# Single-column products between the gate, up and down products of the first expert layer

**Profile.** One profiled execution on the slowest core, in us unless ns is written; L12 is line 12 of the kernel. 1 busy time (PEld: TensorE's weight loads), 2 busy tenths in 40 slices (PEclk: granted clock), 3 DMA queues, 4 the chain that ended last, 5 costly groups with the idle time before them and its releaser, 6 DMA issues.

```text
span 874.0 us, 18696 instructions; the slowest of 8 cores (864.0 to 874.0 us)
## 1 busy us (share of the span) xinstructions
PE 783.4 (90%) x7247; PEld 525.5 (60%) x7254; DVE 587.8 (67%) x1200; ACT 527.4 (60%) x965; POOL 387.3 (44%) x480
## 2 busy tenths in 40 slices
PE   7799898699999898989998989899788999979998
PEld 5574384356565565655565656565466788744477
DVE  2849555688878887887888788878553543357532
ACT  1535322477777777877777777777643665346443
POOL 3425304766757575666666566657431201100000
PEclk9999997999999999999999999999988999999999
DMA  7400000121113212111222042102232002200000
GB/s 216 147 2 0 1 1 0 37 74 56 26 42 94 55 26 80 56 56 49 56 67 63 32 100 66 26 25 68 63 117 97 1 1 97 97 0 2 1 1 7
DMA packets 21555, 43.81 MB, mean 50 GB/s; under 512 B 7677, under 2 KB 10844, under 8 KB 20060
## 3 DMA queue, kind: packets, MB, share of 16 engines
q1 hardware_dynamic: 21468, 42.62, 16.8%
HBM read 31.47 MB, written 0.13 MB: 36 GB/s over the span
## 4 chain that ended last, share of the span: by engine, by line
PE 54%; DVE 20%; issue 9%; ACT 8%; POOL 7%; SPq 1%; DMA 1%; POOLq 0%; DVEq 0%; ACTq 0%
PE PS L1009 7%; DVE ARENA L1181 6%; PE PS L1497 5%; PE PS L1508 4%; PE PS L988 4%; PE PS L161 4%; POOL ARENA L1259 3%; PE PS L971 2%; PE PS L1045 2%; DVE ARENA L1184 2%; PE PS L129 2%; PE PS L1046 2%; PE PS L517 2%; PE PS L522 2%; POOL ARENA L1252 2%
## 5 line engine op out<-in xcount | busy, mean ns | idle before, releaser
L1252 POOL TENSOR_TENSOR ARENA<-ARENA 128x256 f32<-128x256 f32 x192 | 135.6, 731 | 88.3 <-DVE ARENA L1181 88.2
L1009 PE MATMUL PS<-WQKV,Y 128*128 128x512 f32 x288 | 152.5, 632 | 9.9 <-DVE ARENA L1181 5.5
L145 POOL TENSOR_TENSOR LN_R<-LN_S,NHALF 128x2 f32<-128x2 f32 (+1 forms) x32 | 22.1, 698 | 258.6 <-DVE LN_S L140 258.6
L1181 DVE TENSOR_TENSOR ARENA<-PS,ARENA 128x1024 f32<-128x1024 f32 x96 | 117.1, 1220 | 8.8 <-ACT ARENA L1103 8.2
L1239 POOL TENSOR_TENSOR ARENA<-ARENA 128x384 f32<-128x384 f32 x96 | 78.5, 829 | 64.6 <-DVE ARENA L1148 64.6
L1259 POOL TENSOR_TENSOR ARENA<-ARENA 128x512 f32<-128x512 f32 x96 | 98.5, 1053 | 1.9 <-ACT ARENA L1096 0.3
L1103 ACT ACTIVATE ARENA<-PS 128x512 f32<-128x512 f32 x96 | 57.3, 597 | 63.3 <-PE PS L1009 63.3
L1009 PEld LDWEIGHTS PS<-WQKV,Y 128*128 128x128 f32 x288 | 46.9, 190 | 49.9 <-DVE ARENA L1181 22.5
L1065 ACT ACTIVATE ARENA<-PS 128x512 f32<-128x512 f32 x96 | 57.6, 600 | 24.5 <-PE PS L971 24.5
L1018 PE MATMUL PS<-IDF,ARENA 128*128 128x128 f32 x384 | 58.3, 285 | 12.7 <-ACT ARENA L1117 8.2
L1528 ACT ACTIVATE ARENA<-PS,M_B 128x256 f32<-128x256 f32 x96 | 45.1, 474 | 35.0 <-PE PS L1497 34.8
(11 more groups left out here) (341 smaller groups left out, 1584.2 us busy)
## 6 DMA issues: line engine op xcount, KB each, us to landing
WQKV<-L1F_qkv SPq DMA_DIRECT2D x12, 768.0 KB, 4.9
MOEW<-MOEW SPq DMA_DIRECT2D x36, 256.0 KB, 3.4
MOEW<-L2F_w SPq DMA_DIRECT2D x4, 1024.0 KB, 6.7
MOEW<-L3F_w SPq DMA_DIRECT2D x4, 1024.0 KB, 6.1
WO<-L1F_wo SPq DMA_DIRECT2D x6, 512.0 KB
W<-L1F_w SPq DMA_DIRECT2D x6, 341.0 KB
MOEW<-MOEW SPq DMA_DIRECT2D x12, 128.0 KB, 3.2
MOEW<-L0F_g SPq DMA_DIRECT2D x1, 1024.0 KB, 6.4
```

Of the source, the lines that this page charges most:

```text
L1009: pe.matmul(PS[:, proj_bank(p), :], tokens(i % NS)[:, t * P:(t + 1) * P], W_QKV[:, g, q, :], start=True, stop=True).then_inc(p_proj, 1)
L1181: dve.tensor_tensor(L_T12[p % 2].rearrange("p k (h d) -> p k h d", h=8), raw, both, ALU.mult).then_inc(p_t12, 1)
L1252: ins = pool.tensor_tensor(qk[:, :, v, :], t1[:, :, v, :], t2[:, :, 1 - v, :], ALU.add)
```

**Starting point.**

- time, median of 3: 873.99 us (873.1 to 874.27)
- profiled execution, its own time: 875.8 us
- its span, slowest core (4): 874.0 us
- spans of the 8 cores: 864.0 to 874.0 us
- PE busy: 783.4 us (90%)
- PEld busy: 525.5 us (60%)
- DVE busy: 587.8 us (67%)
- ACT busy: 527.4 us (60%)
- POOL busy: 387.3 us (44%)
- mean granted TensorE clock, core 4: 0.974

**Computes.**

```python
def _L0_ffn_ref(x, gate_w, Wg, Wu, Wd):
    ...
    gating, index = jax.lax.top_k(affinity_T, K)
    ...
x = x + _L0_ffn_ref(_layernorm(x, axis=-1), L0_ffn_gate_w, L0_ffn_Wg, L0_ffn_Wu, L0_ffn_Wd)
```

**Patch.** A helper issues a product of the 128x128 centring matrix with its own first column into column 0 of a bank. It is called ahead of each gate product and each up product in the bank that this product then writes, and ahead of the first of each expert's two down products. The long products start a new accumulation and overwrite what it left. There are 16 + 16 + 8 = 40 calls.

```diff
@@ -486,10 +486,16 @@
+        def l0f_pace(pe, bank):
+
+            pe.matmul(PS[:, bank, 0:1], CENTER, CENTER[:, 0:1], start=True, stop=True)
+
         def l0f_down(pe, i):
             e, h = i // 2, i % 2
             if h == 0 and e >= 2:
                 pe.wait_ge(f_kept if e - 2 < NKEPT else f_scaled, e - 1)
+            if h == 0:
+                l0f_pace(pe, D_BANKS[e % 2])
             pe.wait_ge(f_mid, i + 1)
             pe.matmul(PS[:, D_BANKS[e % 2], :], E_D[:, e, h, :], F_H[i], start=h == 0, stop=h == 1).then_inc(f_down, 1)
 
@@ -514,11 +520,13 @@
                 e, h = i // 2, i % 2
                 if i >= 2:
                     pe.wait_ge(f_silu, i - 1)
+                l0f_pace(pe, 2 + i % 2)
                 pe.matmul(PS[:, 2 + i % 2, :], E_G[:, e, h, :], xn, start=True, stop=True)
                 for g in GATE_AT.get((i, 0), ()):
                     l0f_gate(pe, g)
                 if i >= 2:
                     pe.wait_ge(f_up, i - 1)
+                l0f_pace(pe, U_BANKS[i % 2])
                 pe.matmul(PS[:, U_BANKS[i % 2], :], E_U[:, e, h, :], xn, start=True, stop=True).then_inc(f_gu, 1)
```

**Estimate beforehand.** The prediction took TensorE's gate, up and down products to bound the first expert layer. Small products adding 7.9 us, less 1.0 us of returned clock, gave +6.9 us: 880.9 us, range 876.5 to 883.5 us.

**Effect.** The kernel now needs 1.2% more time.

The changed kernel took 883.11 us, median of 4 runs (880.71 to 884.41), beside 873.55 us for the kernel before, median of 4 (871.82 to 874.27). The ratio is 1.0122 with a 95% interval of 1.010 to 1.0144: slower, clear of the noise. On 874 us that is 10.7 us; the two medians by themselves lie 9.6 us apart, also within the interval. A second comparison, first among the experiments, gave 1.0065 (1.0045 to 1.0085). The profiled execution took 880.7 us, and its slowest core, core 7, spans 878.9 us.

A forecast was written before the change was run, and what follows sets the result against it.

The forecast's parts named there:

- 0.20 us: First expert layer, TensorE: each small f32 product costs two passes of about 0.10 us, paced by loads of weights.
- 7.9: First expert layer, TensorE's chain: 39 small products at 0.20 us each add 7.9 us.
- The other way that the prediction named: First expert layer: hidden loads cost 1.2 us, full clock returns 1.9 us: 873.3 us; chances: faster 0.06, within 0.2% 0.12.
- 39 of the 40 as paid in full: First expert layer: only the last down pair's small product is free, as the chain is then on ScalarE and GpSimd.
- 1.0 us back: First expert layer, 60 to 90 us: the thinner stream restores clock, about half of up to 1.9 us.
- +6.9 forecast: First expert layer: 7.9 us of small products less 1.0 us of returned clock, giving 880.9 us.

The follow-up runs named there:

- second comparison: The changed kernel run once more without further edits, beside the kernel before: 881.26 us, median of 10 runs, ratio 1.0065 (1.0045 to 1.0085).

**Why the time rose, and where the prediction was right and wrong.**

**The main cause.** The change made the kernel slower, by 1.22% (1.010 to 1.0144) in the first comparison and 0.65% (0.45 to 0.85%) in a second. Its 40 small f32 products stand on TensorE's chain in a layer that TensorE bounds, and 39 of them cost 0.22 us each, 8.5 us. The layer would take 46.3 us at a full clock and takes 54.8 us with them, on every core of both profiles. The clock that they restore gives back less than that: the layer before took 49.2 us on average over the cores in one profile and 49.1 us in another, so 2.8 to 2.9 us of lowered clock went away. The difference, +5.6 us, is the second comparison's +5.7 us. What the first comparison shows beyond that has no shown cause.

**What one small product costs.** The prediction said 0.20 us: two passes, each paced by its load of weights, because there is only one column to hide a load behind. The runs bear the mechanism out. With the small products doubled the layer grew by another 8.5 us. With bf16 ones, of one pass, it took 50.6 us, 4.3 us over the 46.3. The size was slightly low: 0.11 us for a pass and not 0.10, so 8.5 us and not 7.9. The other way that the prediction named, both loads hidden and 1.2 us in all, did not come about.

**What lies on the chain.** The prediction took 39 of the 40 as paid in full, the last one hidden behind ScalarE and GpSimd. The layer's growth with doubled products, 8.5 = 39 x 0.22, agrees.

**The clock.** The prediction allowed 1.0 us back, half of what the lowered clock cost on the slowest core before. All of it came back: the clock was 1.00 in the layer on all eight cores, in both profiles. On that core it was 48.2 - 46.3 = 1.9 us, on two others 5.2 us. That the thinner stream does this, and not chance, is seen from two runs. With only the 8 small products ahead of the down pairs kept, six cores had the lowered clock again and the time was that of the kernel before (0.9997, 0.998 to 1.0013). With all 39 in one block ahead of the long products, all eight had it.

**The step that failed.** The two errors inside the layer, +0.6 and -0.9 us, nearly cancel, which is luck: +6.6 us measured on the slowest core, +6.9 forecast. What failed is the step from there to the time. The sum 7.9 - 1.0 = 6.9 us was read from one core and added to the time of the kernel before as if the slowest of eight cores moved by just that, with everything behind the layer unchanged, and the range left 2.6 us above the sum for all else. The first comparison came out at +1.22% of 874 us, 10.7 us: 884.7 us on the scale of the time that the prediction started from, outside its range that ended at 883.5. The median itself, 883.11 us, lies just inside, but beside a kernel before of 873.55 us. The second comparison came out at 5.7 us, and there the step held: the mean of the eight cores rose by 5.9 us. The two intervals do not overlap, so about 4 us of the first comparison belong to something other than the layer, which took the same 54.8 us in the profile of either.

**Where those microseconds lie.** By the medians of the counted executions, the difference between the comparisons (9.6 and 5.7 us) comes from both kernels. The kernel before was about 2 us faster in the first comparison (873.55 us, 4 runs) than in the second (875.5 us, 19 executions), and in two later sets it took 874.9 and 875.4 us. The changed kernel was 2 us slower in the first (883.11 us, 4 runs) than in the second (881.15 us, 9 executions). That second part lies in the spread of the cores: in the first comparison the changed kernel's slowest core was 7.0 us above the mean of its eight (6.3 to 8.0 us in the four executions), in the second 4.2 us, and the kernel before was 4.4 us above it there. The mean of the eight was even lower in the first, 873.9 us beside 875.1 us.

The profiles show one place where cores spread, after the layer, in the stage with the last expert layers. Between its first product and the start of the final attention, cores that kept a full clock took about 113.5 us. Those that fell to a lower one took up to 117.8. The changed kernel's windows, cores 4 and then 0, show the two kinds:

```profile
750.00:760.00 10.00, 9.61 (x55) 9.02 (x54) 2.40 (x9) 2.66 (x5) 2.12 (x2) 0.67 0.51 203
750.00:760.00 10.00, 9.69 (x73) 8.67 (x72) 3.22 (x12) 1.93 (x6) 1.34 (x2) 1.00 0.16 66
```

In the changed kernel this stage took 114.9 and 117.2 us on the slowest core of either profile. In the kernel before it took 114.1 and 113.5 us there, while most of its other cores paid 115 to 118 us. Why the slowest core stood out so far in the first comparison stays open. Nine later executions of the same kernel do not repeat it, so the runs don't show that the change does it. With the small products doubled the slowest core stood 3.6 to 13.8 us above the mean in four executions, with bf16 ones 4.1 us on average in eight, so the other changed kernels don't decide it. Another chip, or chance in four executions, can't be ruled out.

**What to carry to other kernels.**

In a dense stream of long products, the load of weights is free only as long as there are columns to hide it behind. A product of one column costs one load for itself per further pass and one for its successor: here 0.22 us in f32, 0.11 us in bf16. Such products can buy back a clock that a dense stream lowers, but the purchase has to be weighed per core: here 8.5 us were paid for 2.8 us. When the time is that of the slowest of eight cores, a forecast from one core's chain needs a range that also holds how far the slowest lies above the mean of the eight, 0.8 to 6.6 us in single executions of the kernel before here.

**What the runs showed of the hardware.**

- A dense stream of f32 products, 0.86 us each, on all eight cores brought lowered clocks of about 0.81 in every profile of the kernel before, with products at 1.05 us. A small product ahead of most of the long ones removed them from the layer in all four profiles of kernels that had it: the changed kernel twice, the doubled one and the bf16 one. With small products ahead of the down pairs alone, cores 4 and 5 ran at 0.93 between 60 and 100 us and cores 6 and 7 of the same die at 1.00: the lowered clock did not take the whole die.
- TensorE busy for 4.00 of 4.00 us with single-column products alone fell to a clock of 0.50, and the first long product behind them took 1.92 us. By the Trainium skill, "TensorE: Matmul & The Clock Gate", Part 1, the gate sets the clock by how busy TensorE has been recently. The busy time of the profile did not tell the clock here: it was full while the clock halved.
- A bf16 small product cost 0.00 us of its own and 0.11 us on the next f32 product. An f32 one cost 0.12 and 0.11 us. In a row of f32 ones a pass took 0.20 us at a clock of 0.50, beside 0.11 us at the full clock.
